# Scattering rows of x to expert slots and slot results to tokens, where rows were gathered

## The chip, the cores and the metric

The kernel runs on one NeuronCore of a Trainium2 chip. The metric is device microseconds of one execution of the whole program. Five engines with their own instruction streams share the core: PE (TensorE, matmuls), DVE (VectorE), ACT (ScalarE), POOL (GpSimd) and SP (SyncE, which here issues DMAs). DMAs are issued by SP (hardware queue) or by POOL (software queue) and are carried by 16 DMA engines.

## The reference, cut to what matters

There are 2,048 tokens (16 tiles of 128) of 256 features. Every token goes to 6 of 32 experts, and through two shared halves.

```python
xn = layernorm(x)
s  = branch(xn)                 # X @ W_Q, rope, relu, tanh(. + b), group norm, transposed
# router: sigmoid scores, best 4 of 8 groups, best 6 of 32 experts, weights normalised * 2.5
gate = zeros(T, E).at[token, idx].add(w)
for e in experts:               # W1 [128,256], W2 [256,128]
    acc += gate[:, e] * (square(relu(xn @ W1[e].T)) @ W2[e].T)
shared = square(relu(xn @ Ws1.T)) @ Ws2.T
out = x + s * silu(shared + acc)
```

## The kernel before, in words

Matmuls run in fp16 with a high and a low part of each operand (three products for one). The experts' part is done in two ways. Six token tiles (`DENSE = (4, 2, 0, 0)`, blocks 0 and 1) go through all experts and are weighed by the gate: a **dense unit** is one expert on 4 tiles, or two experts on 2 tiles, 49 units in all. The other ten tiles (`ROUTED`) are **routed**: their 1,280 tokens with 6 experts each are sorted by expert into 91 slot tiles (`TILES`) of 128 slots; a **slot unit** is 4 of these tiles, 23 units.

`units()` writes down one list of units, and every engine walks the same index k: PE computes the first layer of unit k (`first`), DVE (dense) or ACT (slots) applies the relu, ACT squares and rounds to the high part (`hhi`), and the rest is taken off as the low part (`hlo`, by POOL early on, by DVE later), and PE runs the second layer two or three units later. The list is: 8 early units (EARLY), 12 dense units (LEAD), 23 slot units with 5 dense units strewn in, and 32 dense units as a tail.

**To the slots.** Three DMAs store the fp16 rows of x to the HBM table `xtab`. DVE finds for each token its 6 slot numbers (`slot`, line 1350). Which token sits in which slot (`ids`) is the inverse of that: DVE builds one-hot matrices (`one_hot`, lines 1302 to 1307), PE multiplies them (`place`, line 892), DVE reads the product. Then POOL gathers, one indirect DMA for each slot tile (line 607, 91 of them), into a ring of 8 tiles; a tile is free again when PE has transposed it (`turn_slots`, line 909).

**From the slots.** DVE or ACT copies each pair of result tiles out of PSUM into a ring of 6 (`leave_slots`), SP stores them plainly to `ytab` (line 471). When all are stored, POOL gathers the results of a routed tile, one indirect DMA for each tile and choice (line 617, 60 of them), into a ring of 6; DVE adds each with its weight (`add`, line 1284), 2 for each unit from the fifth unit behind the last slot unit on. When a token tile has all its sums, ACT takes the silu (`silu_sum`), DVE multiplies by the branch and adds x (`finish`, lines 1292 and 1295), and SP stores it.

Weights come in 17 steps of two experts through a ring of 6 (`load_w`); ACT rounds them to fp16 (`high_w`), POOL (first 8 steps) or DVE (`low_w`, line 1171) takes the low part. The ring of weights shares its SBUF bytes with the result rings, so these wait for the last weights.

The loop of DVE, where most of the order is set, is:

```python
for k in range(PLACED, END):
    relu(k); leave_slots(...); low(k - 1); leave_slots(...)
    low_w(s); slot_gates(i); rotate(p); add_bias(p); group_mean(p); group_norm(p)
    for n in range(adds_by(k - 1), adds_by(k)): add(n)
    for j in finishing(k - 1): finish(j)
```

Of the kernel before, what the change touches and what calls it, by code (L numbers as in the profile page):

```python
# [5 lines left out]
ALU = mybir.AluOpType  # L6
ACT = mybir.ActivationFunctionType
# [46 lines left out]
POOL_STEPS = 8  # L54
# [5 lines left out]
YRING = 6  # L60
KRING = 6
AHEAD = 5
OHRING = 4
GRING = 3
LEAD = 12
# [7 lines left out]
MAGIC = 0x5F3759DF  # L73
NEWTON = 3
# [4 lines left out]
def units():  # L79
# [7 lines left out]
    out, n = list(early), LEAD  # L87
    out += dense[:LEAD]
    for g in range(GROUPS):
        out.append(("slots", g, 0))  # L90
        if g * 3 // 10 != (g + 1) * 3 // 10 and g < GROUPS - 4:
            out.append(dense[n])
            n += 1
    return out + dense[n:], len(early)


def build(nc, x, wts, wr, br, wq, hh_b, gn, cos, sin, consts, out, xtab, ytab, gtab):
    with ExitStack() as ctx:
# [21 lines left out]
        yk = stage[:, 0:KRING * D].rearrange("p (n d) -> p n d", d=D)  # L120
        late = stage[:, KRING * D:WRING * WSTEP * WCOLS].rearrange("p (n t d) -> p n t d", t=2, d=D)
# [6 lines left out]
        cst = sb("cst", [P, 3 * P + NT + E])  # L128
        ident = cst[:, 0:P]
        iota = cst[:, 2 * P:3 * P]  # L130
        row_id = cst[:, 3 * P:3 * P + NT]
# [64 lines left out]
        fa = sb("fa", [P, NR, K], F16)  # L196
        fb = sb("fb", [P, NR, K], F16)
        ids = sb("ids", [P, P], I32)
# [8 lines left out]
        hots = xgt[:, 0:2 * OHRING * P * K].rearrange("p (w s r k) -> p w s r k", w=2, k=K, r=P)  # L207
        wq_sb = xgt[:, 2 * OHRING * P * K:2 * OHRING * P * K + 2 * KC * D].bitcast(F32).rearrange("p (k d) -> p k d", d=D)
        spare = xgt[:, 2 * OHRING * P * K + 2 * KC * D:2 * OHRING * P * K + 2 * KC * D + 2 * P].bitcast(F32)

        xb = xgt[:, :].bitcast(F32).rearrange("p (j d) -> p j d", d=D)
        one_a = hots[:, 0]
        one_b = hots[:, 1]
# [21 lines left out]
        xtab_stored = sem("xtab_stored")  # L235
        gt_stored = sem("gt_stored")
        g_landed = [sem(f"g_landed{s}") for s in range(GRING)]
        xg_landed = [sem(f"xg_landed{s}") for s in range(XRING)]
# [31 lines left out]
        ids_ready = sem("ids_ready")  # L270
# [63 lines left out]
        Q_AT = lambda p: EARLY + LEAD - 1 + 3 * p  # L334
# [8 lines left out]
        WK_AT = lambda i: EARLY + LEAD + 3 + i  # L343
        assert SM_AT(PAIRS - 1) < NU and ROOT_AT(0) + NEWTON - 1 <= VAR_AT(HALF)
# [33 lines left out]

        PLACED = EARLY + NR // 2

# [7 lines left out]
        low_by_dve = lambda k: k >= PLACED  # L388
# [50 lines left out]
        def _(sp):  # L439
            def load_x(c):  # L440
                sp.dma_start(xs[:, c * J:(c + 1) * J, :], x[c * J:(c + 1) * J].rearrange("j p d -> p j d"))\
# [9 lines left out]
            def store_xtab(c):  # L451
# [1014 lines left out]
```

## Time and profile before

| | us |
|---|---|
| median of 3 runs (lowest to highest) | 349.96 (348.66 to 351.13) |
| the profiled execution, its own time | 350.32 |
| span of the profiled execution | 348.5 |
| busy PE, DVE, ACT, POOL in that span | 294.7, 268.4, 239.0, 220.0 |

Times in rows are counted from the start of the span. A row of the timeline gives the start, the busy time, the engine, the line, the operation and, in brackets, how long the engine sat idle before and what ended that. A busy time with x2 covers two instructions. The span falls into four parts: up to about 62 us the tokens are normalised and routed; up to about 112 us the dense units of the lead run beside the one-hot work and the first gathers; up to about 242 us the slot units; then the tail of dense units with the sums.

### The profile page before, as it was taken

How to read it: one execution, taken by the hardware profiler on the slowest of the kernel's cores; microseconds unless marked ns; L12 is line 12 of the kernel's file. 1: busy time of each engine (PE TensorE's matmuls, PEld its weight loads, DVE VectorE, ACT ScalarE, POOL GpSimd, SP SyncE). 2: the span in 40 equal slices, each digit the busy share in tenths (PEclk: the TensorE clock that was granted, in tenths of full speed). 3: DMA queues.
4: the chain of work that ended last, by engine and by line, in shares of the span. 5: the costliest groups of instructions: out<-in, count | busy, mean ns of one | idle time of the engine just before them, and what ended most of it. 6: DMA issues, size and time to landing. Idle time of an engine off the chain costs nothing.

```text
span 348.5 us, 8188 instructions
## 1 busy us (share of the span) xinstructions
PE 294.7 (85%) x2716; PEld 231.2 (66%) x2716; DVE 268.4 (77%) x634; ACT 239.0 (69%) x383; POOL 220.0 (63%) x232
## 2 busy tenths in 40 slices
PE   0576796699999998979898999998898997999971
PEld 0343563466778896858787788885575786887861
DVE  3788889998897557677778876468848888689895
ACT  4878799944557968777788688885747645354541
POOL 1984788884587757466666667710167777665770
PEclk9997799879999999999999999999999999899997
DMA  7961226054478448566575746543798776567752
GB/s 253 403 203 61 65 84 194 4 137 148 137 207 303 134 149 247 149 191 202 141 239 152 241 142 231 175 157 120 197 333 247 201 200 184 166 175 210 203 146 87
DMA packets 38762, 62.89 MB, mean 180 GB/s; under 512 B 5026, under 2 KB 26690, under 8 KB 38722
## 3 DMA queue, kind: packets, MB, share of 16 engines
q1 hardware_dynamic: 31474, 42.57, 37.7%
q0 software_dynamic: 7248, 19.80, 20.8%
q8 instruction: 24, 0.39, 0.5%
q14 instruction: 16, 0.13, 0.1%
HBM read 46.66 MB, written 15.70 MB: 179 GB/s over the span
## 4 chain that ended last, share of the span: by engine, by line
PE 42%; DVE 24%; DMA 9%; DVEq 9%; issue 6%; ACT 4%; POOL 3%; ACTq 1%; POOLq 0%; SPq 0%
DVE xs L1284 6%; PE hp L932 5%; DMA wst<-ytab,slot 5%; DVEq L1286 5%; PE rot L909 4%; PE hp L934 3%; DVE hf L1260 3%; DVE hlo L1267 3%; PE bp L892 3%; DMA xgt<-xtab,ids 2%; PE rot L960 2%; PE hp L933 2%; PE hp L945 2%; PE hp L946 2%; PE dp L1001 2%
## 5 line engine op out<-in xcount | busy, mean ns | idle before, releaser
L607 POOL DMA_INDIRECT xgt<-xtab,ids x91 | 93.7, 1030 | 41.9 <-PE rot L909 23.1
L617 POOL DMA_INDIRECT wst<-ytab,slot x60 | 62.5, 1041 | 50.1 <-DMA ytab<-wst 24.2
L688 ACT ACTIVATE hf<-hf 128x512 f32<-128x512 f32 (+1 forms) x80 | 49.8, 623 | 64.2 <-DVE hf L1260 59.0
L1001 PE MATMUL dp<-wt,hhi 128*128 128x256 f16 x204 | 56.0, 275 | 3.9 <-DVE hlo L1267 2.0
L1004 PE MATMUL dp<-wt,hhi 128*128 128x256 f16 x204 | 56.2, 275 | 0.0
L1003 PE MATMUL dp<-wt,hlo 128*128 128x256 f16 x204 | 56.1, 275 | 0.0
L693 ACT ACTIVATE hhi<-hf 128x512 f16<-128x512 f32 (+1 forms) x80 | 49.9, 624 | 5.7
L945 PE MATMUL hp<-xh,wt 128*128 128x512 f16 (+1 forms) x148 | 50.7, 342 | 0.8 <-DVE hf L1260 0.7
L946 PE MATMUL hp<-xh,wt 128*128 128x512 f16 (+1 forms) x148 | 50.7, 342 | 0.0
L947 PE MATMUL hp<-xh,wt 128*128 128x512 f16 (+1 forms) x148 | 50.5, 341 | 0.0
L1267 DVE SCALAR_TENSOR_TENSOR hlo<-hf,hhi 128x512 f16<-128x512 f32 (+1 forms) x67 | 45.8, 683 | 3.7 <-ACT hhi L693 3.6
L703 ACT ACTIVATE xgt<-rot 128x1024 f16<-128x1024 f16 (+1 forms) x46 | 46.0, 1000 | 1.9 <-PE rot L909 1.9
L1277 DVE COPY wst<-rot 128x512 f32<-128x512 f32 (+1 forms) x35 | 23.7, 679 | 30.4 <-PE rot L962 30.1
L932 PE MATMUL hp<-xgt,wt 128*128 128x128 f16 x182 | 38.3, 224 | 2.6 <-issue 1.6
L1260 DVE SCALAR_TENSOR_TENSOR hf<-hp,gate_bc 128x512 f32<-128x512 f32 x48 | 32.9, 685 | 7.9 <-PE hp L947 5.4
L934 PE MATMUL hp<-xgt,wt 128*128 128x128 f16 x182 | 38.3, 225 | 0.0
L933 PE MATMUL hp<-xgt,wt 128*128 128x128 f16 x182 | 37.3, 219 | 0.0
L1284 DVE SCALAR_TENSOR_TENSOR xs<-wst,wk,xs 128x256 f32<-128x256 f32 x60 | 28.9, 481 | 7.1 <-DMA wst<-ytab,slot 4.5
L909 PE MATMUL rot<-id,xgt 128*128 128x128 f16 x364 | 27.7, 219 | 2.7 <-DVE wst L1277 2.2
L960 PE MATMUL rot<-wt,hhi 128*128 x91 | 24.9, 274 | 5.8 <-DVE hlo L1267 3.9
L1001 PEld LDWEIGHTS dp<-wt,hhi 128*128 128x128 f16 x204 | 22.2, 109 | 8.6 <-DVE hlo L1267 2.8
L909 PEld LDWEIGHTS rot<-id,xgt 128*128 128x128 f16 x364 | 23.4, 98 | 4.8 <-DVE wst L1277 2.8
(174 smaller groups left out, 693.4 us busy)
## 6 DMA issues: line engine op xcount, KB each, us to landing
gate_bc<-gtab SPq DMA_DIRECT2D x48, 256.0 KB, 4.2
ytab<-wst SPq DMA_DIRECT2D x45, 256.0 KB, 3.1
wst<-in_wts SPq DMA_DIRECT2D x17, 512.0 KB, 5.9
xs<-in_x SPq DMA_DIRECT2D x4, 512.0 KB, 5.4
xgt<-in_x SPq DMA_DIRECT2D x4, 512.0 KB, 6.3
out<-xgt SPq DMA_DIRECT2D x16, 128.0 KB, 3.7
xtab<-xn SPq DMA_DIRECT2D x3, 512.0 KB, 3.0
xgt<-xtab,ids POOLq DMA_INDIRECT x91, 3.5
```

The lines of the kernel that those rows point to most:

```text
L607: nc.gpsimd.indirect_dma_start(xg[:, a % XRING, :, :].rearrange("p h d -> p (h d)"), None, xtab, bass.IndirectOffsetOnAxis(ids[:, a:a + 1] ...
L617: nc.gpsimd.indirect_dma_start(yk[:, n % KRING, :], None, ytab, bass.IndirectOffsetOnAxis(slot[:, n // K, n % K:n % K + 1], 0))\
L693: nc.scalar.activation(hhi[:, k % HRING, 0:width(k)], hf[:, k % HP, 0:width(k)], ACT.Copy)\
L909: mm = nc.tensor.transpose(turned(bank_of["turn", k, h])[:, q, half * KC + kc, :], xg[:, a % XRING, half, kc * P:(kc + 1) * P], id16[:, :])
L932: nc.tensor.matmul(o, hi, xt[:, a % TRING, kc, :], start=(kc == 0), stop=False)
L945: nc.tensor.matmul(o, hi, xhi, start=(kc == 0), stop=False)
L946: nc.tensor.matmul(o, hi, xlo, start=False, stop=False)
L947: mm = nc.tensor.matmul(o, lo, xhi, start=False, stop=(kc == KC - 1))
L1001: nc.tensor.matmul(o, hhi[:, k % HRING, hcols], hi, start=(e == 0 and q % 2 == 0), stop=False, skip_group_check=True)
L1003: nc.tensor.matmul(o, hlo[:, k % HRING, hcols], hi, start=False, stop=False, skip_group_check=True)
L1004: mm = nc.tensor.matmul(o, hhi[:, k % HRING, hcols], lo, start=False, stop=(e == N - 1), skip_group_check=True)
L1267: nc.vector.scalar_tensor_tensor(hlo[:, k % HRING, 0:width(k)], hf[:, k % HP, 0:width(k)], 1.0, hhi[:, k % HRING, 0:width(k)], ALU.mult, A ...
```

## The change

Both indirect steps turn from gathers into scatters, and what is read back is read by plain DMAs.

- x: POOL scatters each routed token tile once for each of its 6 choices, straight out of SBUF to the slots of `xtab` (60 indirect DMAs), as soon as `slot` is known. SP first fills all 91 tiles of `xtab` with zeros (13 DMAs of 128x3584 fp16, from a stretch that POOL has set to zero), since some slots stay empty. SP then loads the slot tiles in pairs by plain DMAs.
- y: POOL scatters each of the 91 result tiles to its tokens' places in `ytab`, straight out of the result ring (now 9 pairs). Then each routed tile's 6 results are read by one plain DMA issued from POOL (10 of 128x1536 floats, a ring of 3).
- The inverse (`place_of`) is needed for the y scatters only: `one_hot` runs once in two units over the lead, with 91 columns and a code that carries token and choice.
- The order: 27 dense units in the lead (12 before), none among the slots, 22 in the tail (32 before). Adds begin 8 units behind the last slot unit (5 before), 4 for each unit (2 before). `finish` moves from DVE to POOL. POOL takes the low part of 5 weight steps (8 before) and of 6 units (13 before), DVE the others; weight steps follow one for each unit. The Newton steps of the second block's gates go from POOL to DVE.
- x is loaded with four consecutive tokens to a partition, and ACT's copy after the transposes (`copy_x`) writes them back in order with a stride.

```diff
-POOL_STEPS = 8
+POOL_STEPS = 5
+POOL_LOWS = 6
-YRING = 6
-KRING = 6
-AHEAD = 5
+YRING = 9
+KRING = 3
+CLEAR = 7
-LEAD = 12
+LEAD = 27
+ADDS = 4
...
     for g in range(GROUPS):
         out.append(("slots", g, 0))
-        if g * 3 // 10 != (g + 1) * 3 // 10 and g < GROUPS - 4:
-            out.append(dense[n])
-            n += 1
-    return out + dense[n:], len(early)
+    return out + dense[LEAD:], len(early)
...
+        HOT_AT = lambda i: EARLY + 1 + 2 * i
...
-        ADD_AT = LAST + 5
-        adds_by = lambda k: max(0, min(NR * K, 2 * (k - ADD_AT + 1)))
+        ADD_AT = LAST + 8
+        adds_by = lambda k: max(0, min(NR * K, ADDS * (k - ADD_AT + 1)))
...
+            def load_slots(g, h):
+                own = pairs_of(tiles_of(g))[h]
+                if g == 0 and h == 0:
+                    sp.wait_ge(x_placed, 16 * NR * K)
+                    sp.wait_ge(place_ready, 1)
+                    sp.wait_ge(wqlo_ready, 1)
+                if own[-1] >= XRING:
+                    sp.wait_ge(t_done, own[-1] - XRING + 1)
+                at = own[0] % XRING
+                sp.dma_start(xg[:, at:at + len(own), :, :].rearrange("p a h d -> p a (h d)"),
+                             xtab[own[0] * P:(own[-1] + 1) * P, :].rearrange("(a p) d -> p a d", p=P))\
+                  .then_inc(xg_landed[at // 2], 16)
...
+            for n in range(0, TILES, CLEAR):
+                sp.dma_start(own_rows[:, n * 2 * D:(n + CLEAR) * 2 * D], zeros).then_inc(x_cleared, 16)
...
+            pool.wait_ge(xlo_ready, NT)
+            pool.wait_ge(slot_ready, 1)
+            pool.wait_ge(x_cleared, 16 * (TILES // CLEAR))
+            for i in range(NR):
+                for k in range(K):
+                    place_x(i, k)
+            pool.wait_ge(place_ready, 1)
+            for v in range(len(slot_exits)):
+                place_y(v)
             for s in range(YRING):
-                pool.wait_ge(y_stored[s], 16 * len(range(s, len(slot_exits), YRING)))
+                pool.wait_ge(y_stored[s], 16 * sum(len(leaves[k][h]) for k, h in slot_exits[s::YRING]))
+            for i in range(KRING):
+                load_results(i)
+            for k in range(LAST, END):
+                for i in range(adds_by(k - 1) // K, adds_by(k) // K):
+                    if i + KRING < NR:
+                        load_results(i + KRING)
+                for j in FINISH:
+                    if max(finish_at[j] + 1, LAST) == k:
+                        finish(j)
...
             def one_hot(i):
+                if i == 0:
+                    dve.wait_ge(x_cleared, 16 * (TILES // CLEAR))
...
-                nc.vector.tensor_tensor(one_a[:, s], iota6[:, :, :], fa[:, i, :].unsqueeze(1).broadcast_to([P, P, K]),
-                                        ALU.is_equal)
                 nc.vector.tensor_tensor(one_b[:, s], iota6[:, :, :], fb[:, i, :].unsqueeze(1).broadcast_to([P, P, K]),
                                         ALU.is_equal)
-                dve.drain()
-                nc.vector.tensor_scalar(one_a[:, s], one_a[:, s], row_id[:, ROUTED[i]:ROUTED[i] + 1], None, ALU.mult)\
-                  .then_inc(one_ready, 1)
+                for k in range(K):
+                    op = nc.vector.tensor_scalar(one_a[:, s, k, 0:TILES], iota[:, 0:TILES], fa[:, i, k:k + 1],
+                                                 code[:, i, k:k + 1], ALU.is_equal, ALU.mult)
+                op.then_inc(one_ready, 1)
```

**DVE behind the slot numbers.** `xgt` holds the one-hot matrices here; in the rows of the change L1225 is `low_w`, L1314 the gated relu, L1321 the low part, L1352 and L1355 `one_hot`. Before:

```order
L1361 TENSOR_SCALAR eoff<-eoff 1x128
L1302 TENSOR_TENSOR xgt<-iota6,fa 128x768
L1304 TENSOR_TENSOR xgt<-iota6,fb 128x768
L1307 TENSOR_SCALAR xgt<-xgt,cst 128x768
L1302 TENSOR_TENSOR xgt<-iota6,fa 128x768
L1304 TENSOR_TENSOR xgt<-iota6,fb 128x768
L1307 TENSOR_SCALAR xgt<-xgt,cst 128x768
L1260 SCALAR_TENSOR_TENSOR hf<-hp,gate_bc 128x512
```

With the change:

```order
L1442 TENSOR_SCALAR eoff<-eoff 1x128
L1225 SCALAR_TENSOR_TENSOR wt<-wst,wt 128x2x512
L1321 SCALAR_TENSOR_TENSOR hlo<-hf,hhi 128x512
L1225 SCALAR_TENSOR_TENSOR wt<-wst,wt 128x2x512
L1450 TENSOR_SCALAR hbs<-hbs 128x256
L1451 SCALAR_TENSOR_TENSOR wqlo<-xgt,wqhi 128x512
L1314 SCALAR_TENSOR_TENSOR hf<-hp,gate_bc 128x512
L1321 SCALAR_TENSOR_TENSOR hlo<-hf,hhi 128x512
L1225 SCALAR_TENSOR_TENSOR wt<-wst,wt 128x2x512
L1314 SCALAR_TENSOR_TENSOR hf<-hp,gate_bc 128x512
L1321 SCALAR_TENSOR_TENSOR hlo<-hf,hhi 128x512
L1225 SCALAR_TENSOR_TENSOR wt<-wst,wt 128x2x512
```

The first gated relu stood behind two rounds of one-hot work and stands now behind two weight steps, and the relus that follow have a low part and a weight step between them.

**DVE in the tail.** L1284 and L1340 are the adds, L1292 and L1295 `finish`. Before, a unit or two, then a finish:

```order
L1260 SCALAR_TENSOR_TENSOR hf<-hp,gate_bc 128x512
L1267 SCALAR_TENSOR_TENSOR hlo<-hf,hhi 128x512
L1284 SCALAR_TENSOR_TENSOR xs<-wst,wk,xs 128x256 x2
L1292 TENSOR_TENSOR xs<-tz,xn16 128x256
L1295 TENSOR_TENSOR xgt<-xs,xgt 128x256
```

With the change, 15 units like this one, the first three with a group norm as well:

```order
L1314 SCALAR_TENSOR_TENSOR hf<-hp,gate_bc 128x512
L1321 SCALAR_TENSOR_TENSOR hlo<-hf,hhi 128x512
L1291 TENSOR_TENSOR xn16<-xn16,wst 128x2x256
L1340 SCALAR_TENSOR_TENSOR xs<-wst,wk,xs 128x256 x4
L1314 SCALAR_TENSOR_TENSOR hf<-hp,gate_bc 128x512
```

DVE has four adds between two relus where it had two, and no finish.

**POOL from the scatters on.** With the change (before it was 91 gathers `xgt<-xtab,ids`, then 60 `wst<-ytab,slot`, and nothing else):

```order
L628 DMA xtab<-xn16,slot 11648x512 x60
L637 DMA ytab<-wst,place_of 28672x256 x91
L646 DMA wst<-ytab 128x1536 x5
L652 TENSOR_TENSOR xs<-tz,xn16 128x256
L655 TENSOR_TENSOR xgt<-xs,xgt 128x256
L652 TENSOR_TENSOR xs<-tz,xn16 128x256
L655 TENSOR_TENSOR xgt<-xs,xgt 128x256
L646 DMA wst<-ytab 128x1536
```

The 60 indirect DMAs come first and the 91 second, and the two operations of each finish follow among the loads.

## Rows read from the trace of the kernel before

**Rows 1.** Busy time by stretch: us, busy (instructions) of each engine, clock, DMA share, GB/s

```profile
60.00:92.00 32.00, 27.86 (x161) 18.75 (x161) 28.65 (x41) 20.54 (x30) 22.08 (x26) 0.89 0.36 107
116.00:242.00 126.00, 116.64 (x1325) 98.57 (x1322) 89.39 (x186) 101.25 (x152) 75.01 (x77) 1.00 0.58 178
242.00:342.00 100.00, 90.62 (x709) 71.11 (x707) 82.11 (x159) 52.97 (x94) 62.47 (x60) 0.98 0.71 202
```

**Rows 2.** Timeline of DVE, 58 to 68 us: slot numbers, first gated relu

```profile
58.65 0.19 DVE L1350 TENSOR_SCALAR slot<-top_s 128x60 int32<-128x60 f32 x1
...
67.88 0.68 DVE L1260 SCALAR_TENSOR_TENSOR hf<-hp,gate_bc 128x512 f32<-128x512 f32 x1
```

**Rows 3.** Page, transfer rate in 40 slices; DMA issues, KB each, us to landing

```profile
GB/s 253 403 203 61 65 84 194 4 137 148 137 207 303 134 149 247 149 191 202 141 239 152 241 142 231 175 157 120 197 333 247 201 200 184 166 175 210 203 146 87
...
ytab<-wst SPq DMA_DIRECT2D x45, 256.0 KB, 3.1
...
xgt<-xtab,ids POOLq DMA_INDIRECT x91, 3.5
```

**Rows 4.** Timeline of DVE, 96 to 103 us: dense unit with two weight steps

```profile
96.08 0.67 DVE L1267 SCALAR_TENSOR_TENSOR hlo<-hf,hhi 128x512 f16<-128x512 f32 x1
96.68 2.34 DVE L1171 SCALAR_TENSOR_TENSOR wt<-wst,wt 128x1024 f16<-128x1024 f32 x2
98.95 0.67 DVE L1260 SCALAR_TENSOR_TENSOR hf<-hp,gate_bc 128x512 f32<-128x512 f32 x1
```

**Rows 5.** Timeline of POOL: gathers beside those weight steps and later

```profile
96.79 1.92 POOL L607 DMA_INDIRECT xgt<-xtab,ids  x1 [0.30 <-issue]
99.01 0.95 POOL L607 DMA_INDIRECT xgt<-xtab,ids  x1 [0.30 <-issue]
...
106.84 0.94 POOL L607 DMA_INDIRECT xgt<-xtab,ids  x1 [1.19 <-PE rot L909]
...
126.46 0.94 POOL L607 DMA_INDIRECT xgt<-xtab,ids  x1 [0.30 <-issue]
```

**Rows 6.** Group of the x gathers: count, busy us, mean ns, idle us before

```profile
L607 POOL DMA_INDIRECT xgt<-xtab,ids x91 | 93.7, 1030 | 41.9 <-PE rot L909 23.1 <-issue 18.8
```

**Rows 7.** Timeline of ACT and DVE: first and last slot relu, first copy of results

```profile
115.98 0.59 ACT L683 ACTIVATE hf<-hp 128x512 f32<-128x512 f32 x1
...
238.37 0.49 ACT L683 ACTIVATE hf<-hp 128x384 f32<-128x384 f32 x1 [0.26 <-PE hp L934]
...
125.25 0.69 DVE L1277 COPY wst<-rot 128x512 f32<-128x512 f32 x1 [3.49 <-PE rot L962]
```

**Rows 8.** Timeline of DVE, 242 to 260 us: first relu of the tail, first add

```profile
242.53 0.68 DVE L1260 SCALAR_TENSOR_TENSOR hf<-hp,gate_bc 128x512 f32<-128x512 f32 x1
...
257.90 0.49 DVE L1284 SCALAR_TENSOR_TENSOR xs<-wst,wk,xs 128x256 f32<-128x256 f32 x1 [2.56 <-DMA wst<-ytab,slot]
```

**Rows 9.** Timeline of DVE, 328 to 346 us: units of the tail, the end

```profile
328.57 0.69 DVE L1260 SCALAR_TENSOR_TENSOR hf<-hp,gate_bc 128x512 f32<-128x512 f32 x1 [0.20 <-PE hp L947]
329.18 0.68 DVE L1267 SCALAR_TENSOR_TENSOR hlo<-hf,hhi 128x512 f16<-128x512 f32 x1
329.78 1.06 DVE L1284 SCALAR_TENSOR_TENSOR xs<-wst,wk,xs 128x256 f32<-128x256 f32 x2
331.04 0.69 DVE L1260 SCALAR_TENSOR_TENSOR hf<-hp,gate_bc 128x512 f32<-128x512 f32 x1 [0.20 <-issue]
...
339.19 0.76 DVE L1267 SCALAR_TENSOR_TENSOR hlo<-hf,hhi 128x512 f16<-128x512 f32 x1
```

**Rows 10.** Timeline of DVE and POOL, 61 to 88 us: one operation alone, and beside POOL

```profile
62.08 0.54 DVE L1304 TENSOR_TENSOR xgt<-iota,fb 128x768 f16<-128x768 f16 x1
...
86.72 1.52 DVE L1304 TENSOR_TENSOR xgt<-iota,fb 128x768 f16<-128x768 f16 x1
...
86.34 1.48 POOL L575 TENSOR_TENSOR hlo<-hf,hhi 128x512 f16<-128x512 f32 x1 [3.68 <-ACT hhi L693]
...
45.56 0.67 POOL L575 TENSOR_TENSOR hlo<-hf,hhi 128x256 f16<-128x256 f32 x1
```

More of the change, by code:

```diff
@@ L506, in _ @@
                 load_gate(n)
-            load_w(8)
-            load_w(9)
+            for s in range(8, WRING + POOL_STEPS):
+                load_w(s)
             f = 0
@@ L621, in _, with place_x, place_y @@
-            for n in range(NR * K):
-                gather_result(n)
+            def place_x(i, k):
+                nc.gpsimd.indirect_dma_start(xtab, bass.IndirectOffsetOnAxis(slot[:, i, k:k + 1], 0),
+                                             xn16[:, ROUTED[i], :, :].rearrange("p h d -> p (h d)"), None)\
+                  .then_inc(x_placed, 16)
+            def place_y(v):
+                own = leaves[slot_exits[v][0]][slot_exits[v][1]]
+                wait_y(pool, v)
+                for q, a in enumerate(own):
+                    nc.gpsimd.indirect_dma_start(ytab, bass.IndirectOffsetOnAxis(place_of[:, a:a + 1], 0),
+                                                 ysb[:, v % YRING, q, :], None).then_inc(y_stored[v % YRING], 16)
@@ L1362, in _ @@
             dve.wait_ge(consts_ready, 2)
-            for i in range(NR):
-                one_hot(i)
-                if i % 2 == 1:
-                    relu(EARLY + i // 2)
-            dve.wait_ge(one_used, NR)
-            nc.vector.tensor_scalar(spare[:, :], flat_q[:, 0:P], 0.0, row_id[:, ROUTED[-1]:ROUTED[-1] + 1], ALU.is_equal, ALU.mult)
-            dve.drain()
-            nc.vector.scalar_tensor_tensor(ids[:, :], flat_q[:, 0:P], -1.0, spare[:, :], ALU.add, ALU.add).then_inc(ids_ready, 1)
+            for k in range(POOL_LOWS, EARLY):
+                if k > POOL_LOWS:
+                    low(k - 1)
+                if k - 1 >= POOL_STEPS:
+                    low_w(k - 1)
             dve.wait_ge(wq_ready, 1)
@@ L1375, in _ @@
                                            ALU.mult, ALU.subtract).then_inc(wqlo_ready, 1)
-            for k in range(PLACED, END):
+            for k in range(EARLY, END):
                 if k < NU and not by_act(k):
@@ L1388, in _ @@
                             leave_slots(i, h)
-                for s in range(POOL_STEPS, WSTEPS):
-                    if k == PLACED + ((s - POOL_STEPS) // 2 if s < WRING + POOL_STEPS else s - POOL_STEPS - 3):
-                        low_w(s)
+                if k - 1 < WSTEPS:
+                    low_w(k - 1)
+                for i in range(NR):
+                    if k == HOT_AT(i):
+                        one_hot(i)
+                if k == HOT_END:
+                    read_places()
+                for n in range(NEWTON + 1):
+                    if k == GROOT_AT(n):
+                        gate_root(n)
                 for c in ROUTED_CHUNKS:
-                    if c not in BLOCKS and k == PLACED + 5 + c:
+                    if c not in BLOCKS and k == GATES_AT + c:
                         weigh(c)
```

208 lines of the change are left out of this document (116 added, 92 removed).

## The prediction

> **What bounds the kernel now.** I read first the busy times by stretch. The reader is to see that no engine is full for long, but that PE does most of its waiting elsewhere than one would hope: among the slot units it is busy 116.6 of 126 us, in the tail 90.6 of 100 us, and in the stretch with the one-hot work 27.9 of 32 [rows 1]. Then the timeline of DVE. The slot numbers are there at 58.65 us, yet the first gated relu runs at 67.88, behind one-hot work [rows 2]. In the tail DVE sets the pace: a unit with relu, low part and two adds takes 2.47 us from relu to relu (328.57 to 331.04) and DVE waits 0.2 of them [rows 9]. Third, POOL. A gather costs 0.95 us and 0.30 of issue where nothing disturbs it, and 41.9 us of POOL's time before gathers are waiting [rows 5, 6]. So before, x gathers keep pace with PE and the result gathers lie beside 32 dense units. The kernel is a chain of four stretches, and I follow the change through them, as the time at which each can begin. (A time below is counted as in the trace; k is the unit.)
>
> **Part 1: zeros and routing.** The new zeros are 13 x 128 x 7,168 bytes = 11.9 MB on the queue behind x, the first weights and constants. The rate reached 403 GB/s in the second slice (8.7 to 17.4 us) [rows 3]; at 400 the zeros take 30 us, from about 18 to 48 us, ahead of the slot numbers at 58.65 [rows 2]. They are hidden by the routing, with 10 us to spare; without that cover each us late moves the scatters and, since `one_hot(0)` waits for them on DVE, the units behind it. Weight steps 6 and 7 queue behind them and are wanted at about 60 us. POOL's own clearing and the strided `copy_x` have no row; I take nothing, with 0 to 4 us as bounds (eight copies of some 1 us, at most half as long again). The three removed stores were hidden as well.
>
> **Part 2: the lead.** DVE now does two weight steps, low parts and the split of W_Q before the first gated relu. A weight step costs (98.95 - 96.68) / 2 = 1.14 us, a low part 0.60 [rows 4]; from 61.6 us the first relu comes at about 66, 2 us sooner than 67.88. Each of the next ten units has relu 0.61, low part 0.60, a weight step 1.14 and half a one-hot: one comparison of 0.54 [rows 10] and six small ones, not seen before, between nothing and 0.19 each (the 60 columns of `slot` [rows 2]); I take 0.16, so 1.5 in all, 0.75 a unit. That is 3.1, with waits 3.2 us: k = 18 at 98. The 16 units after it are PE's: 90.6 us for 32 units in the tail is 2.8 each [rows 1]; k = 34 comes at 98 + 44.8 = 142.8. The first slot relu could follow 5 us later, at 148.
>
> Beside this POOL scatters x 60 times from 59.3 us. No scatter is in the trace. The nearest rows are gathers of the same 128 rows of 1 KB: 1.25 us apart undisturbed; 3.47 us for two (1.92 + 0.30 + 0.95 + 0.30), so 1.73, where DVE runs two weight steps a unit; and 1.31 on the average over 15 steps from 106.84 to 126.46, with few or none [rows 5]. I take 1.42 for the 27 that lie beside single weight steps and 1.28 for the other 33: 80.6 us. They end at 139.9, land 3.5 later [rows 3], then SP wakes and loads the first pairs: 0.5 + 3.6. The slot tiles are in SBUF at 147.5, while PE wants them at 142.8: a stall of some 5 us. What PE still has to do then (transposes, a dense unit of 2.8, half a slot unit) is about 6: first slot relu at 153.5.
>
> What the trace shows here is that a gather that starts with a weight step takes 1.92 us, and one clear of them 0.95. The Trainium skill (SBUF — State Buffer, Who interferes with whom) says of a two-input operation of DVE that it takes only the shared read interface, while descriptor generation needs the write interface (inferred there); by it the scatters would keep 1.25, end at 134.3, and the sum would be 5.5 us less. The trace disagrees, so my sum goes by the rows.
>
> **Part 3: the slot units.** Before, 22 steps lie between 115.98 and 238.37 [rows 7], with 5 dense units among them: (122.4 - 5 x 2.8) / 22 = 4.93 us each. All the queries stay in this stretch; three of the branch's transposes leave it. So 106.5 us: the last slot relu is at 260.0. SP's plain loads are free of POOL and have nearly two units of lead; I cost them at nothing (if they were late, PE would wait as it did for gathers).
>
> POOL's 91 scatters of y begin with the first copy out of PSUM, 9.3 us behind the first slot relu (125.25 - 115.98), at 162.8. Their pitch is between 1.25 and the mean 1.03 + 0.30 = 1.33 [rows 6]; I take 1.29: 117.4 us, so four take 5.16 us against PE's 4.84. POOL is slower than PE, and ends at 280.2. The ring of nine pairs bears that lag (7 us, against 18 tiles of 1.29 us). Then nothing hides it: 3.5 us to land, a load of 786 KB (3.1 for 256 KB [rows 3], and 1.5 for the rest at 350 GB/s): the first results are there at 288.3. DVE would be ready at 260.0 + 4.2 (238.37 to 242.53 [rows 7, 8]) + 7 x 2.8 + 1.2 = 285.0. It waits 3.3 us, as it waited 2.56 before [rows 8]. Behind the waiting add on DVE stand all further relus, so PE stops two units later.
>
> **Part 4: the tail.** From the first add to the last: 60 adds at 0.58 (two take 1.06, each 0.48 [rows 9]) are 34.8; 14 pairs of relu and low part at 1.21 are 16.9; two group norms of 0.6 are 1.2: 52.9 us, all on DVE one after the other. A unit takes 3.6 us where it took 2.47 or, with a finish of 0.84, 3.3; PE needs but 2.8, and starves. This is the step that costs most: half the adds used to lie beside dense units for which the tail now has no room, and the first 7 of 22 units have none.
>
> The 28 operations of 14 finishes have gone to POOL. There they are not free for DVE: beside a POOL operation of 1.48 us a comparison of DVE took 1.52 instead of 0.54 [rows 10]. A 128x256 of POOL takes about 0.65 (0.67 [rows 10]). Each may cost DVE between nothing and 0.65; a relu reads PSUM and one tile only, and part passes in waits, so I take 0.3: 8.4 us. The last add ends at 288.3 + 52.9 + 8.4 = 349.6. From the last low part to the end were 348.5 - 339.19 = 9.3 us [rows 9], and two finishes on POOL take 1.4 more (four operations of 0.65 and drains, against four of 0.42).
>
> **Sum.** Span 349.6 + 9.3 + 1.4 = 360.3, and 1.8 around it (350.32 - 348.5): **362 us**, against 350.32 of the profiled execution and 349.96 of the median, which agree.
>
> **Rivals.**
>
> *Light scatters, light finishes.* Scatters keep 1.25 everywhere and POOL's finishes fall into gaps of DVE. Then x ends at 134.3 and is loaded at 142; slots start with the lead, 148; last slot relu 254.5; y from 157.3 to 271.1, results at 279.2; DVE's first add 279.5; plus 52.9, 9.3, 1.4 and 1.8: 345 us, a gain. It decides when both prices fall at once. For it: most single gathers took 0.95. Against it: [rows 10], and the 1.92 [rows 5]. Chance 0.25, over 341 to 353.
>
> *Full blocking in the tail.* All 28 operations of POOL hold DVE for their whole 0.65: 18.2 instead of 8.4, 372 us. The pair in [rows 10] looks like that. The Trainium skill (same page and section) has it as a rule: of a two-input DVE operation and a GpSimd operation that reads SBUF, the second to issue blocks until the first ends; the trace agrees (1.52 against 0.54). Chance 0.2.
>
> *Dear scatters.* Writing scattered rows to HBM holds POOL longer than reading them, say 1.42 throughout: x loaded at 152.1, first slot relu 158.1, y from 167.4 to 296.6, results at 304.7, end 304.7 + 52.9 + 8.4 + 10.7 + 1.8 = 378. It decides from about 1.26 in the slot units on, each 0.1 there costing 9 us. Nothing in the trace speaks for either sign. Chance 0.12.
>
> *Late zeros.* They need 11.9 MB / 41 us = 290 GB/s. At 200, the rate of many later slices [rows 3], they end near 78 and everything moves by 19: 381. Against it: large pieces, and an idle queue after 20 us. Chance 0.05.
>
> My own forecast, 353 to 367, has 0.38. What can be told from no change in this kernel is about 1%, so 346.5 to 353.5. Faster than that: 0.12, half of the first rival. Within: its other half and the low edge of the forecast, 0.17. Slower: 0.71. The range of 8 in 10 takes in the first rival's value and full blocking and leaves out most of the dear cases: 346 to 376.
>
> **What would show it.** Right: x scatters from 59 to about 140 us; PE waiting for the first slot load some 5 us; slot units 4.8 to 4.9 apart; y scatters without gaps to about 280; DVE waiting once, for the first results; then DVE without idle time, relus 3.6 to 4.6 apart, PE busy under 80% in the tail; adds longer than 0.48 wherever POOL runs a finish. Wrong: scatters well off 1.3 us; zeros still moving after 58 us; DVE with gaps between adds; adds of 0.48 throughout; or a first part that is several us longer by itself.

## The result, and the profile after

The changed kernel takes **416.5 us** (median of 10 runs, 413.3 to 418.9) against 349.0 us of the kernel before in the same comparison: ratio 1.192, 95% interval 1.186 to 1.197. The prediction said 362 us, with a range of 346 to 376. The sign was right, the size was not: 55 us are missing from the sum. The profiled execution took 417.4 us, its span 415.6.

The page of the changed kernel, busy times and then the 40 slices (10.4 us each) of PE and of its granted clock:

```profile
PE 313.2 (75%) x2716; PEld 235.0 (57%) x2716; DVE 271.8 (65%) x666; ACT 246.1 (59%) x380; POOL 227.4 (55%) x249
...
PE   0555497667667876979999989999989958539652
...
PEclk9995699868888989898999999999989969868965
...
GB/s 302 359 425 424 315 120 189 246 249 250 142 151 140 175 116 81 71 184 153 129 215 194 216 208 207 216 211 166 107 147 294 294 223 104 169 161 200 155 51 50
```

PE is at 80% or more without a break only from slice 19 to 32, in the slot units and the dense units right behind them. The granted clock stays at 9 tenths from slice 20 to 29 and is at 8 or less in many slices on either side. The zeros move at 425 GB/s in slices 3 and 4 and are over by 52 us, ahead of the slot numbers: the rival of late zeros is excluded. By stage (length, then the busy time of each engine, the granted clock, the DMA share and GB/s):

```profile
0.00:72.00 72.00, 39.99 (x346) 26.63 (x347) 48.11 (x226) 60.48 (x90) 46.99 (x59) 0.88 0.80 308
72.00:103.00 31.00, 20.93 (x116) 12.33 (x115) 21.04 (x42) 15.62 (x23) 24.30 (x23) 0.80 0.73 245
103.00:167.00 64.00, 47.27 (x292) 30.20 (x291) 39.15 (x95) 20.78 (x32) 36.07 (x36) 0.87 0.41 133
167.00:194.00 27.00, 24.82 (x188) 18.03 (x187) 11.80 (x25) 13.00 (x19) 0.00 (x0) 0.90 0.43 133
194.00:299.00 105.00, 100.94 (x1223) 87.67 (x1222) 71.62 (x144) 90.63 (x133) 71.98 (x73) 1.00 0.61 189
299.00:332.00 33.00, 29.80 (x220) 22.30 (x217) 23.55 (x47) 16.58 (x30) 19.99 (x22) 0.95 0.69 231
332.00:405.00 73.00, 46.48 (x328) 36.23 (x328) 55.52 (x91) 27.39 (x53) 22.85 (x33) 0.81 0.49 154
405.00:415.60 10.60, 3.02 (x14) 1.64 (x12) 1.03 (x1) 1.66 (x4) 5.19 (x7) 0.50 0.15 49
```

In the second and third row, the one-hot part of the lead, no engine is busy for four fifths of the time: DVE has 21 of 31 us and PE 21 of 31, which took 27.9 of 32 before [rows 1]. Two engines that are both idle a third of the time may be waiting for each other. In the last row but one, the adds, DVE is idle for 17 of 73 us, where I had it busy throughout. That is one of the signs of being wrong that the prediction names; the first part that is several us longer is another.

The milestones of the prediction beside what was measured. The last column is that step's share of the 55.3 us by which the span (415.6) misses the forecast span (360.3):

| us | forecast | measured | share |
|---|---|---|---|
| slot numbers | 58.65 | 66.98 | |
| first gated relu | 66 | 72.0 | +6.0 |
| x scatters, start of the first to end of the last | 59.3 to 139.9 | 68.05 to 149.7 | |
| first slot relu | 153.5 | 193.6 | +34.1 |
| last slot relu | 260.0 | 298.7 | -1.4 |
| y scatters, the same | 162.8 to 280.2 | 205.1 to 322.8 | |
| first add | 288.3 | 331.8 | +4.8 |
| end of the last add | 349.6 | 404.9 | +11.8 |
| end | 360.3 | 415.6 | 0.0 |

The scatters cost what I said (81.7 us for 60, 117.7 for 91), and so did the slot units. The miss lies in the routing, the lead and the tail. Three readings of the trace gave the suspects.

**Routing.** The groups of `copy_x` and of PE's router behind it (busy time, mean ns of one, idle time ahead and what ended it):

```profile
L700 ACT ACTIVATE xh<-rot 128x1024 f16<-128x1024 f16 x8 | 18.8, 2480 | 0.3 <-PE rot L882 0.3
...
L893 PE MATMUL bp<-brhi,ones 1*128 1x32 f16 x16 | 3.3, 203 | 18.3 <-ACT xh L700 18.3
```

The eight copies take 2.48 us each and PE waits 18.3 us for them; I had bounded them at 1.5 us.

**Lead.** PE and DVE around one one-hot, in order of start (start, duration, and in brackets the idle time ahead):

```profile
96.53 0.27 PE L1057 MATMUL dp<-wt,hhi 128*128 128x256 f16 x1
99.90 0.48 PE L945 MATMUL bp<-xgt 128*128 128x91 f16 x6 [3.10 <-DVE xgt L1355]
100.22 0.38 PE L998 MATMUL hp<-xh,wt 128*128 128x512 f16 x1
```

```profile
95.53 0.69 DVE L1314 SCALAR_TENSOR_TENSOR hf<-hp,gate_bc 128x512 f32<-128x512 f32 x1 [1.45 <-PE hp L1000]
96.14 0.68 DVE L1321 SCALAR_TENSOR_TENSOR hlo<-hf,hhi 128x512 f16<-128x512 f32 x1
96.74 1.22 DVE L1225 SCALAR_TENSOR_TENSOR wt<-wst,wt 128x1024 f16<-128x1024 f32 x1
97.87 0.55 DVE L1352 TENSOR_TENSOR xgt<-iota,fb 128x768 f16<-128x768 f16 x1
98.34 1.50 DVE L1355 TENSOR_SCALAR xgt<-cst,fa 128x91 f16<-128x91 f32 x6
102.33 0.69 DVE L1314 SCALAR_TENSOR_TENSOR hf<-hp,gate_bc 128x512 f32<-128x512 f32 x1 [2.49 <-PE hp L1000]
```

PE stops in `place` (L945) until DVE has the one-hot (3.10 us). Behind it, in PE's order, stands the first layer (L998) that DVE's next relu needs, so DVE then stops for 2.49 us. One engine works while the other waits, and they swap. PE also runs at its lower clock for part of this stretch, where the granted clock is 0.80: the matmuls of 512 columns start 0.43 us apart at 89.7 us and 0.21 apart at 94.3.

**Tail.** POOL from the first finish on:

```profile
343.18 0.53 POOL L646 DMA_DIRECT2D wst<-ytab  x1 [5.03 <-DVE xs L1340]
343.72 0.75 POOL L652 TENSOR_TENSOR xs<-tz,xn 128x256 f32<-128x256 f32 x1
352.48 0.72 POOL L655 TENSOR_TENSOR xgt<-xs,xgt 128x256 f32<-128x256 f32 x1 [8.02 <-issue]
353.16 0.73 POOL L652 TENSOR_TENSOR xs<-tz,xn 128x256 f32<-128x256 f32 x1
354.03 0.72 POOL L655 TENSOR_TENSOR xgt<-xs,xgt 128x256 f32<-128x256 f32 x1
```

Between the two operations of the first finish POOL does nothing for 8 us, between those of the second 0.15 us. The program has a drain there in both. ACT then waits for the row, and in ACT's order the squares of the next unit stand behind that:

```profile
353.30 0.42 ACT L788 ACTIVATE tz<-xs 128x256 f32<-128x256 f32 x1 [7.26 <-POOL xgt L655]
353.62 0.61 ACT L743 ACTIVATE hf<-hf 128x512 f32<-128x512 f32 x1
```

### The profile page after: what moved, and what is told of

It is laid out like the page before. It is cut to its first block, busy times and chain, and to the rows that moved or that the text cites. A ratio compares the mean times of both kernels' runs of the same rounds, so it can differ in the third digit from the quotient of the medians.

```text
span 415.6 us, 8231 instructions
## 1 busy us (share of the span) xinstructions
PE 313.2 (75%) x2716; PEld 235.0 (57%) x2716; DVE 271.8 (65%) x666; ACT 246.1 (59%) x380; POOL 227.4 (55%) x249
## 4 chain that ended last, share of the span: by engine, by line
PE 18%; issue 16%; POOL 15%; DVE 4%; DMA 3%; POOLq 2%; ACTq 1%; ACT 1%; DVEq 1%; SPq 0%
POOL ytab L637 11%; PE rot L962 2%; POOL xgt L655 2%; POOLq L653 2%; PE hp L985 2%; PE hp L987 2%; PE rot L1013 1%; PE hp L986 1%; DMA ytab<-wst,place_of 1%; DMA wst<-ytab 1%; PE dp L1054 1%; PE dp L1056 1%; DMA xgt<-xtab 1%; PE hp L1000 1%; PE dp L1057 1%
## 5 line engine op out<-in xcount | busy, mean ns | idle before, releaser
L637 POOL DMA_INDIRECT ytab<-wst,place_of x91 | 90.3, 992 | 82.8 <-DVE wst L1331 56.6
L628 POOL DMA_INDIRECT xtab<-xn,slot x60 | 63.7, 1062 | 19.2 <-issue 19.2
L1054 PE MATMUL dp<-wt,hhi 128*128 128x256 f16 x204 | 61.5, 302 | 7.9 <-DVE hlo L1321 7.8
L1314 DVE SCALAR_TENSOR_TENSOR hf<-hp,gate_bc 128x512 f32<-128x512 f32 x48 | 33.1, 690 | 49.7 <-PE hp L1000 47.1
L1321 DVE SCALAR_TENSOR_TENSOR hlo<-hf,hhi 128x512 f16<-128x512 f32 x74 | 54.5, 737 | 15.3 <-ACT hhi L748 15.2
L1056 PE MATMUL dp<-wt,hlo 128*128 128x256 f16 x204 | 61.3, 301 | 0.0
L1057 PE MATMUL dp<-wt,hhi 128*128 128x256 f16 x204 | 60.8, 298 | 0.0
L998 PE MATMUL hp<-xh,wt 128*128 128x512 f16 (+1 forms) x148 | 55.3, 374 | 1.5 <-DVE hf L1314 1.5
L1000 PE MATMUL hp<-xh,wt 128*128 128x512 f16 (+1 forms) x148 | 56.3, 381 | 0.0
L999 PE MATMUL hp<-xh,wt 128*128 128x512 f16 (+1 forms) x148 | 55.9, 378 | 0.0
L1340 DVE SCALAR_TENSOR_TENSOR xs<-wst,wk,xs 128x256 f32<-128x256 f32 x60 | 33.2, 554 | 9.8 <-DMA wst<-ytab 5.5
L987 PE MATMUL hp<-xgt,wt 128*128 128x128 f16 x182 | 37.4, 224 | 0.0
L985 PE MATMUL hp<-xgt,wt 128*128 128x128 f16 x182 | 37.3, 224 | 0.1
L986 PE MATMUL hp<-xgt,wt 128*128 128x128 f16 x182 | 36.5, 219 | 0.0
L1054 PEld LDWEIGHTS dp<-wt,hhi 128*128 128x128 f16 x204 | 23.9, 117 | 17.3 <-DVE hlo L1321 9.3
L655 POOL TENSOR_TENSOR xgt<-xs,xgt 128x256 f32<-128x256 f32 x16 | 11.9, 745 | 36.0 <-issue 35.1
```

The lines of the kernel that those rows point to most:

```text
L628: nc.gpsimd.indirect_dma_start(xtab, bass.IndirectOffsetOnAxis(slot[:, i, k:k + 1], 0), xn16[:, ROUTED[i], :, :].rearrange("p h d -> p (h ...
L637: nc.gpsimd.indirect_dma_start(ytab, bass.IndirectOffsetOnAxis(place_of[:, a:a + 1], 0), ysb[:, v % YRING, q, :], None).then_inc(y_stored[ ...
L998: nc.tensor.matmul(o, hi, xhi, start=(kc == 0), stop=False)
L999: nc.tensor.matmul(o, hi, xlo, start=False, stop=False)
L1000: mm = nc.tensor.matmul(o, lo, xhi, start=False, stop=(kc == KC - 1))
L1054: nc.tensor.matmul(o, hhi[:, k % HRING, hcols], hi, start=(e == 0 and q % 2 == 0), stop=False, skip_group_check=True)
```

## Experiments: each suspect alone

All are compared with runs of the kernel before on the same chip; a difference between two kernels is the difference of their ratios times 350 us. A ratio is known to 0.005 or 0.008 either side, so such a difference to some 3 us.

**e1: place behind the second layer.**

```
-                place([i for i in range(NR) if HOT_AT(i) + 1 == k])
...
                     second_dense(k - 3)
+                place([i for i in range(NR) if HOT_AT(i) + 1 == k])
```

> PE's place matmuls stand behind first and second_dense of the same unit instead of ahead of them; nothing else changes. Theory A (PE waits for DVE's one-hot before it may start the next first layer, and DVE then waits for that first layer, with a lower granted clock as the price of the idling): most of the lead's excess goes. The first slot relu comes 20 to 30 us sooner (193.6 to about 168, where it meets the end of the x scatters at 149.7 plus landing, load and two units), the time falls from 416.5 to 387 to 397, and PE's wait for one-hot operations in front of its matmuls falls from 28.6 us below 8. Theory B (DVE itself is the bound of the lead: relu, low part, weight step and one-hot beside POOL's scatters): the wait moves but the lead keeps its 4.3 us per unit; within 5 us of 416.5.

Measured: 398.2 us, ratio 1.135 (1.129 to 1.140), 20 us less, and 1 us above the range expected by theory A; the first slot relu comes at 171.8 us where 168 was expected. The windows of the lead:

```profile
72.00:102.00 30.00, 25.69 (x189) 17.95 (x187) 29.78 (x57) 22.46 (x32) 25.14 (x16) 1.00 0.78 250
102.00:142.00 40.00, 39.13 (x294) 28.66 (x293) 35.37 (x96) 18.66 (x31) 31.15 (x30) 1.00 0.57 188
142.00:172.00 30.00, 14.17 (x115) 10.62 (x114) 4.56 (x7) 7.84 (x12) 12.15 (x13) 0.72 0.48 150
```

DVE is busy 29.8 of 30 us and then PE 39.1 of 40, at a granted clock of 1.00 instead of 0.80 and 0.87. The last but one gated relu of the lead comes at 145.0 instead of 181.6 us: the order of two neighbours in PE's program cost 36 us. Only 20 of them reach the end, since PE now waits for x rows, as the third row shows:

```profile
162.09 2.08 PE L962 MATMUL rot<-id,xgt 128*128 128x128 f16 x16 [15.78 <-DMA xgt<-xtab]
```

Theory A holds; so does the rest of my sum for the lead, except that the stall behind it is 15.8 us and not 5. DVE's work was not the bound in the changed kernel: theory B would have kept 4.3 us a unit. How much of the 36 us is waiting and how much the lower clock, no run separates.

**e2 and e4: how copy_x writes.** e2 writes whole runs:

```
-  own = by_quad(xh)[:, :, :, c, :, 2 * (i % 2):2 * (i % 2) + 2].rearrange("p h k r t -> p t (h k) r")
+  own = xh[:, :, :, 2 * i * P:(2 * i + 2) * P].rearrange("p h k (t r) -> p t (h k) r", t=2)
```

> copy_x writes each 128 columns of xh side by side, as before the change, instead of every fourth element. The readers are unchanged, so the tokens within a chunk stand in another order than the reference's for routing and dense experts; amounts and counts of work are the same. Theory A (the write with 8 bytes between 2-byte elements is what makes copy_x 2.48 us): each of the eight copies takes 1.0 to 1.1 us, the slot numbers come at 58.5 to 60 instead of 66.98, the time falls by 6 to 9 us, to about 409. Theory B (the copies are slow since they read PSUM while something else does, or the 11.9 MB of zeros and their issue delay the routing): copies stay above 1.8 us and the time within 2 us of 416.5.

e4 keeps every element's place and changes only the order in which they are written:

```
-  own = by_quad(xh)[...].rearrange("p h k r t -> p t (h k) r")
-  nc.scalar.activation(own, turned(i % 2), ACT.Copy)
+  own = by_quad(xh)[...].rearrange("p h k r t -> p (h k) r t")
+  nc.scalar.activation(own, turned(i % 2).rearrange("p t m r -> p m r t"), ACT.Copy)
```

> copy_x writes the same elements to the same places, but in the order in which the two tiles of a copy alternate: two neighbouring elements (4 bytes), then a gap of 4 bytes; the read of PSUM strides instead. Theory A1 (the cost is per write that doesn't touch its neighbour): 1.2 to 1.8 us per copy and 3 to 6 us off the time, about 412. Theory A2 (any step other than 1 in the last dimension of the write or of the read costs the same, or the read now does): 2.4 us or more per copy, within 1.5 us of 416.5.

Measured: e2 407.3 us, ratio 1.163 (1.155 to 1.170); e4 406.5 us, ratio 1.159 (1.153 to 1.165): 10 and 11 us less. The copies in e4:

```profile
L700 ACT ACTIVATE xh<-rot 128x1024 f16<-128x1024 f16 x8 | 7.9, 1017 | 2.2 <-PE rot L882 2.2
```

The copy takes 1.02 us in either, and the slot numbers come at 58.4 us in both. Theory A1 was right on the direction, but it expected 1.2 to 1.8 us for a copy and 3 to 6 us off the time: pairs of neighbours cost no more than whole runs, even with a gap behind each pair and a read of PSUM that strides. The write of single 2-byte elements 8 bytes apart costs 2.4 times as much, and e2, which changes the write alone, shows that it is the write. The Trainium skill (ScalarE: Activation LUTs, What ACT_TABLE_LOAD costs) gives one element per cycle at 1.2 GHz for every function, and 186 ns more for a copy with constant scale and bias, and it names no pattern of the write: an estimate of 1.04 us for these 1,024. The trace agrees for runs and pairs (1.02) and differs for the single elements (2.48).

**b2: the same write in the kernel before.** The reverse edit, in the kernel before, where the copy is L645.

> The kernel before, with copy_x writing every fourth element as in the changed kernel (x is loaded as before, so the tokens within a chunk stand in another order for routing and dense experts; the amount of work is the same). Theory A (the strided write costs its 8 x 1.46 us on the path of the routing, whatever else the kernel does): 7 to 11 us slower, ratio 1.02 to 1.03. Theory B (part of the 10 us gained by pairs comes from the changed kernel's own order): under 5 us.

Measured: 357.6 us, ratio 1.027 (1.020 to 1.033), 9.3 us more.

```profile
L645 ACT ACTIVATE xh<-rot 128x1024 f16<-128x1024 f16 x8 | 18.8, 2486 | 0.3 <-PE rot L829 0.3
```

The same part costs the same in both kernels.

**e3: no drain in finish.**

```
-  nc.gpsimd.tensor_tensor(acc[:, j, :], tz[...], sm[:, j, :], ALU.mult)
-  pool.drain()
+  nc.gpsimd.tensor_tensor(acc[:, j, :], tz[...], sm[:, j, :], ALU.mult).then_inc(fin_mul, 1)
+  pool.wait_ge(fin_mul, FINISH.index(j) + 1)
```

> In finish, the drain of POOL between the product and the sum gives way to a semaphore that the product raises; loads of results stay POOL's. Theory A (the drain waits for the transfer that POOL has just started): the second operation of each finish follows within 1 us instead of 5 to 9 after a load of results, ACT no longer waits 33 us for rows, and the last add comes 8 to 15 us sooner: 402 to 409. Theory B (the tail is DVE's 52.9 us of work plus contention, the finishes merely wait beside it): POOL's pause goes and the time falls by less than 4 us.

Measured: 412.8 us, ratio 1.174 (1.167 to 1.182), 6 us less, which is the range of neither theory (402 to 409; less than 4 off). The last add starts at 394.3 instead of 404.1, as theory A said, and the adds take 63.7 us from the start of the first to that of the last. But between it and the end lie 17.4 us instead of 11.5. The instructions at the end of the program (duration min/median/max in ns, start):

```profile
L106 POOLq DRAIN  x1: 9105/9105/9105, 402.4 to 402.4; - x1
```

POOL's last transfer was started at 376.6 us. The drain that nobody had asked for until 402.4 still took 9.1 us. So my account of the pause in finish (the drain waits for the transfer just started) was wrong in part: the price is not the rest of a transfer. It comes once, with the first drain after POOL has issued transfers, even 26 us after.

The trace of the kernel before has such a drain as well, which I had not read. It is the one at the end of POOL's program, reached with one gather still queued, and it ends 5.5 us behind that gather:

```profile
L98 POOLq DRAIN  x1: 7168/7168/7168, 338.5 to 338.5; - x1
```

**e5: loads of results on SP.** `load_results` moves, word for word, from POOL's program to SP's; the first three stand at the unit ahead of the first add.

> The ten loads of results are issued by SP instead of POOL (same rows, same waits, at the same unit); finish keeps its drain. The kernel without a drain in finish left a drain of 9.1 us at POOL's very end. Theory A (a drain of POOL waits for whatever POOL's own queue still has to do, so it is short once POOL starts no transfer in the tail): at most one long drain is left, near the last y scatter and beside other work, the pauses of 5 to 9 us behind loads go, and no long drain stands at the end; the last add comes about 10 us sooner and the time falls by 9 to 13 us, to about 405. Theory B (the pause belongs to the arrival of 786 KB in SBUF, by whichever queue): the pauses stay, and the time is within 3 us of 416.5.

Measured: 401.6 us, ratio 1.155 (1.148 to 1.162), 13 us less. All drains of `finish`, first in the changed kernel (L653), then here (L661):

```profile
L653 POOLq DRAIN  x16: 812/1496/9145, 343.2 to 410.9; - x16
```

```profile
L661 POOLq DRAIN  x16: 809/1085/8280, 335.8 to 394.6; - x16
```

In the changed kernel six of the sixteen take 6.3 to 9.1 us, each the first behind a load. Here one does (8.28 us, at 335.8), 16 us behind the start of the last y scatter, with other work beside it. Theory A's numbers came out; its mechanism is the once-per-series price that e3 showed. Theory B (the arrival of the data, by whichever queue) is excluded, as the same data arrive. Why the first drain behind transfers costs 6 us or more, no run shows.

## Experiments: together, and what is left

**e6: the three mends together** (e1, e4, e5).

> place behind the second layer, copy_x in pairs and loads of results on SP, together. Theory A (the three causes lie on one path one after the other and add up: 20, 10 and 10 us): 374 to 380. Theory B (they hide each other, or SP's loads and output stores stand in each other's way): above 385.

Measured: 374.9 us, ratio 1.078 (1.071 to 1.085), 40 us less than the changed kernel; alone they gave 20, 11 and 13. So they lie on one path, one behind the other, as theory A said. POOL during the one-hots of this kernel:

```profile
68.53 1.29 POOL L644 DMA_INDIRECT xtab<-xn,slot  x1 [0.30 <-issue]
70.12 0.96 POOL L644 DMA_INDIRECT xtab<-xn,slot  x1 [0.31 <-issue]
71.39 2.19 POOL L644 DMA_INDIRECT xtab<-xn,slot  x1 [0.30 <-issue]
73.89 2.50 POOL L644 DMA_INDIRECT xtab<-xn,slot  x1 [0.30 <-issue]
76.69 0.96 POOL L644 DMA_INDIRECT xtab<-xn,slot  x1 [0.30 <-issue]
```

With DVE busy without gaps, the first 27 steps from scatter to scatter take 47.6 us, 1.76 each, and the other 32 take 1.30: the scatters end at 149.4 us, 90 us after their start, and PE waits 15.9 us for x at the end of the lead. In e1, which keeps DVE as busy, the 27 steps take 47.6 us as well; in the changed kernel, where DVE idled, they took 38.0 (1.41). The scatter of 2.50 us starts with a weight step and outlasts the comparison behind it and three of the small ones. Its own 0.96 and the weight step's 1.22 make 2.18, the length of the scatter of 2.19 us, so more than the weight step must have held the other; which of the operations behind it, no run separates.

**e7: 32 dense units in the lead** (`LEAD = 32`, otherwise e6).

> The three mends and 32 dense units ahead of the slot units instead of 27. With place moved PE waited 15.8 us for x rows at the end of the lead, room for five units of 2.7 us. Theory A (the lead is now bound by the x scatters, the tail by DVE, so five relus and low parts of 1.21 us leave the tail for nothing): 5 to 8 us less than the kernel with 27. Theory B (five more relus slow the scatters by as much, or the tail is bound by something else than DVE's sum of work): within 2 us of it.

Measured: 376.1 us, ratio 1.080 (1.075 to 1.086): nothing gained, so theory A's number failed. SP of this kernel:

```profile
289.48 0.36 SPq L492 DMA_DIRECT2D gate_bc<-gtab  x1
304.53 0.35 SPq L510 DMA_DIRECT2D out<-xgt  x1
304.93 0.43 SPq L506 DMA_DIRECT2D xgt<-in_x  x1
305.40 0.45 SPq L492 DMA_DIRECT2D gate_bc<-gtab  x1
306.17 1.41 SPq L502 DMA_DIRECT2D wst<-ytab  x3
```

The first output store (L510) waits for a finish, which waits on POOL for the last y scatter and the drain that stands behind it, and the loads of results (L502) stand behind that store. POOL reaches this drain while scatters are still queued:

```profile
L661 POOLq DRAIN  x16: 807/1029/17480, 286.2 to 369.1; - x16
```

It lasts from 286.2 to 303.7 us, 8.8 us beyond the end of the last scatter (294.9).

**e9: the first stores behind the first loads** (e7, with SP's stores due before the first add issued after the loads).

> The kernel with 32 units in the lead, but SP issues the first output stores behind the first three loads of results. In the kernel with 32 they were issued at 306.2 us, behind a store that waited for a finish of POOL, which stood behind the y scatters (to 294) and a drain of some 8 us. Theory A (that order alone ate the gain of the longer lead): the loads are issued near 297.5, the first add comes at about 303 instead of 312.5, and the time is 6 to 9 us below 376. Theory B (the tail is not limited by the first results but by something that the longer lead moves with it): within 2 us of 376.

Measured: 368.4 us, ratio 1.055 (1.050 to 1.060), 9 us less than e7. The loads go out as soon as the scatters have landed:

```profile
292.35 0.36 SPq L492 DMA_DIRECT2D gate_bc<-gtab  x1
298.36 1.28 SPq L502 DMA_DIRECT2D wst<-ytab  x3
304.75 0.34 SPq L510 DMA_DIRECT2D out<-xgt  x1
```

So the reading of e7 is shown, and against e6 the five units are worth 8 us in the lead once the order lets them. The order gives e6 nothing to gain: there the loads go out at 297.7 us, 3.5 behind the last scatter.

**e8 and e10: finish on DVE again** (its two operations as in the kernel before), with 27 and with 32 units.

> The three mends, and the two operations of each finish on DVE again (0.42 us each) instead of POOL (0.7 to 1.0). Theory A (as in the prediction: DVE's own work sets the tail, and POOL's operations cost it only part of their length): adds fall from 0.55 to about 0.48 us, 4 us less, DVE has 28 x 0.5 = 14 us more to do: 6 to 10 us slower than the three mends alone. Theory B (full blocking: POOL's operations hold DVE for their whole length): within 2 us of it or faster.

> 32 units in the lead and finish on DVE again. The early finishes need neither POOL nor its drain, so SP's stores hold nothing up. Theory A (as for the stores behind the loads): first add at about 301, 367 to 371. Theory B (DVE with 14 us more of its own work is now the bound): 374 or more.

Measured: e8 376.7 us, ratio 1.081 (1.075 to 1.086), against 1.078 of e6: no difference that can be told. Theory A, the prediction's own picture, wanted 6 to 10 us more, so by the number theory B came out. e10 369.4 us, ratio 1.057 (1.052 to 1.062), against 1.055 of e9. The adds in e6, and then in e8:

```profile
L1341 DVE SCALAR_TENSOR_TENSOR xs<-wst,wk,xs 128x256 f32<-128x256 f32 x60 | 33.5, 559 | 11.2 <-DMA wst<-ytab 6.8
```

```profile
L1328 DVE SCALAR_TENSOR_TENSOR xs<-wst,wk,xs 128x256 f32<-128x256 f32 x60 | 29.0, 483 | 10.7 <-DMA wst<-ytab 6.4
```

Its mechanism did not. Beside POOL's finishes an add takes 76 ns more, 4.5 us for 60, and low parts 710 instead of 684 ns, 1.9 for 73. That contention of 6.4 us is less than my 8.4, and far from the 18.2 of full blocking. From the start of the first add to that of the last it is 60.4 us in e6 and 64.0 in e8, but what follows to the end is 10.2 and 8.2: a finish on POOL is slower where nothing is beside it. The first add comes 1.2 us sooner in e8. Moving the finishes to POOL was worth nothing that can be told. Of e10, the first add (303.5) and the time speak for theory A; DVE isn't the bound by itself: in e8 it is busy for 56 of the 64 us of the adds.

POOL has no finish to wait for in e8 and e10, and reaches the drain at the end of its program with scatters still queued:

```profile
L106 POOLq DRAIN  x1: 23857/23857/23857, 278.3 to 278.3; - x1
```

This one (e8) ends at 302.2 us, 7.5 behind the end of the last scatter, and holds up nothing.

**b1: the kernel before with place behind.**

> The kernel before, with its place matmuls behind the second layer. Its trace has one wait of PE for a one-hot, of 2.4 us. Theory A (before, one-hots came in a burst ahead of only six units, and the x gathers are ready well ahead of the slots, so the order costs nothing): within 0.5% of before. Theory B (the order costs the kernel before as well): 2 to 4 us faster.

Measured: 349.9 us against 349.5, ratio 1.0035 (1.0004 to 1.0067), over five rounds. Theory A: the same order costs nothing here. The difference that I give for it, one-hots in one burst ahead of a short stretch of dense units, is argued from one wait of 2.4 us in its trace and not varied by itself.

None of these kernels beats the kernel before. For the best, e9, the rest can be read from the milestones: against the kernel before, the first slot relu is 48.0 us later (164.0 against 116.0, with 20 more dense units ahead of it), the slot units are 17.1 us shorter, and from the last slot relu to the end it is 15.0 us shorter (95.1 against 110.1). Sum: 15.9, and the spans differ by 364.4 - 348.5 = 15.9. Twenty dense units moved to the front, and the tail gives back little: it now waits 33.2 us from the last slot relu to the first add (19.5 before) and then has four adds a unit.

## Why the prediction was wrong, step by step

- **Part 1, zeros:** right (over by 52 us, 48 forecast). **`copy_x`:** wrong. "At most half as long again" had no row behind it, and the bound failed: 2.48 us against 1.02. It is worth 10 us (e2, e4, b2); the slot numbers came 8.3 us late. The first gated relu came only 6 late, since from the slot numbers to it lie 5.0 us where my sum had 7.4.
- **Part 2, the failed step:** "That is 3.1, with waits 3.2 us: k = 18 at 98". Here the ten units took 5.25 us each, since 0.1 us for the waits stood for 2 us, and the 16 behind them, still with half of the one-hots, took 4.0 each instead of 2.8. I added up DVE's work and asked whether DVE could do it, and never asked what PE has queued behind `place`. The term is not a mis-sized cost but a missing mechanism: a wait put ahead of the work that its producer needs next. With it removed the ten units take 3.3 us each and the following ones 2.7 (e1, e6), as forecast. This step carries 34 of the 55 us: 20 in the ten units and 19 in the 16, less the 6 by which the rest to the first slot relu, with hardly a wait for x rows (2.2 us), was shorter.
- **Part 2, scatters:** the price was right for this kernel (1.41 against 1.42), by luck, because DVE idled. With DVE at work it is 1.76, so my stall of 5 us becomes 15.9 (e6). The Trainium skill's inference that a two-input operation of DVE leaves descriptor generation alone (SBUF — State Buffer, Who interferes with whom) fails again: the scatter with a weight step beside it took 2.19 us against 0.96.
- **Part 3:** near in each size: 105.1 us for the slot units (106.5), 117.7 for the y scatters (117.4), one wait of DVE for the first results of 5.5 us (3.3). The 4.8 us of the table are the 1.4 that the slot units gave back, a first y scatter 2.2 us later behind the first slot relu, 0.3 in the scatters, and 0.9 more from the end of the last scatter to the first add.
- **Part 4, the failed step:** "all on DVE one after the other", 52.9 + 8.4. I counted POOL's finish as four operations "and drains" and gave a drain no price, though the trace of before had one of 7.2 us. Six of them took 6.3 to 9.1 us, and through ACT's order they reached DVE. From the start of the first add to the end of the last it was 73.0 us; without the pauses it is 64.4 (e3) and 61.2 (e6), where the sum had 61.3. That this agrees so well is in part luck: in e6 DVE is busy for 53.6 of the 61.2 us and idle for 7.6, where the sum had no idle time, and the contention was 6.4 instead of 8.4.
- **Reading of [rows 6]:** of POOL's 41.9 us ahead of gathers, 23.1 are waits for PE and 18.8 are issue; I called all of it waiting. The sum doesn't use it.
- **Rivals:** "light scatters" and "dear scatters" both fell, the scatter has the price of the gather (0.96 against 0.94 us at least). "Full blocking" fell as a size. None of the rivals held the true case, so the range, worked out from them, missed it. The kernel with the three mends (374.9 us) is the nearest to what I had described, and it is still 13 us above 362: the lead is 12 longer, by the stall of 15.9 us above all, and the way from the last slot relu to the first add 5, with smaller gains elsewhere.

## What to carry to other kernels

When an in-order engine gets a wait for something that another makes late in its own round, write down what stands behind that wait and who needs it: if the producer of the awaited thing is also the consumer of what stands behind it, the two engines take turns and each one's work is added to the other's. A synchronising instruction that the change puts into a loop (here POOL's drain) needs a price of its own, and its row can stand where nobody looks, at the end of the program before; a changed access pattern needs one too. And where a mend makes an engine busy, price again what slowed down beside it: the scatters were cheap only while DVE was idle.

## What the runs showed of the hardware

- The first drain of POOL behind transfers that POOL has issued took 6.3 to 9.1 us, also 16 us (e5) and 26 us (e3) after the last of them was started, and 7.2 in the kernel before; a second drain without a new transfer took 1.9 us at most. Reached while indirect stores were still queued, it took 17.5 us (e7) and 23.9 (e8), to 8.8 and 7.5 us behind the end of the last of them.
- An ACT copy of 128x1024 from PSUM to 2-byte elements took 1.02 us with neighbours written in runs or in pairs, 2.48 us with single elements 8 bytes apart.
- An indirect store of 128 rows of 1 KB took POOL 0.96 us at the least, like the indirect load; with a weight step of DVE beside it 2.19 us, and beside several operations of DVE in a row up to 2.50 (e6).
